# Reordering the preparation stage of a fused attention and mixture kernel

**Trace summary.** One profiled execution on the slowest core, in us unless ns is written; L12 is line 12 of the kernel. 1 busy time (PEld: TensorE's weight loads), 2 busy tenths in 40 slices (PEclk: granted clock), 3 DMA queues, 4 the chain that ended last, 5 costly groups with the idle time before them and its releaser, 6 DMA issues.

```text
span 248.1 us, 4021 instructions
## 1 busy us (share of the span) xinstructions
PE 232.7 (94%) x1355; PEld 157.3 (63%) x1355; DVE 177.5 (72%) x514; ACT 118.0 (48%) x240; POOL 123.4 (50%) x173
## 2 busy tenths in 40 slices
PE   7769999999999999999999999999999999999993
PEld 2339877778888788788745555545554453666542
DVE  2996674587888768988679998899988995117033
ACT  2137853321202212000566666666666578785830
POOL 8168981876898947746142701537005370263100
PEclk9979999999999999999999999999999999999999
DMA  6913039997750799500000003950000000000102
GB/s 187 413 50 159 3 63 208 269 188 128 141 155 4 124 134 141 145 14 0 3 1 0 0 8 46 148 69 1 7 3 0 0 3 7 0 3 24 61 3 86
DMA packets 6990, 18.59 MB, mean 75 GB/s; under 512 B 1708, under 2 KB 2220, under 8 KB 6068
## 3 DMA queue, kind: packets, MB, share of 16 engines
q1 hardware_dynamic: 6376, 17.60, 32.3%
q10 hardware_dynamic: 592, 0.71, 0.9%
HBM read 10.77 MB, written 1.08 MB: 48 GB/s over the span
## 4 chain that ended last, share of the span: by engine, by line
PE 54%; DVE 19%; POOL 7%; ACT 6%; issue 5%; DMA 4%; SPq 4%; DVEq 0%; ACTq 0%
PE banks L1149 12%; PE banks L1078 11%; PE banks L1132 10%; PE banks L1053 9%; DVE banks L844 5%; PE banks L1093 5%; DVE mx L839 4%; ACT prob L642 3%; PE banks L1168 3%; DMA k_stack<-kT_hi 2%; DMA xs<-in_x 2%; PE banks L1035 2%; SPq L334 2%; ACT act_t L620 1%; POOL q_stack L471 1%
## 5 line engine op out<-in xcount | busy, mean ns | idle before, releaser
L642 ACT ACTIVATE prob<-banks 128x512 f32<-128x512 f32 (+2 forms) x160 | 76.9, 560 | 31.0 <-PE banks L1132 30.7
L1053 PE MATMUL banks<-k_stack,q_stack 128*128 128x512 f32 (+3 forms) x192 | 62.3, 355 | 2.0 <-DVE mx L839 1.2
L844 DVE CUSTOM_DVE_ANT_0 banks<-banks,mask_w 128x128 f32<-128x128 f32 (+3 forms) x128 | 59.5, 513 | 4.2 <-PE banks L1053 3.7
L504 POOL TENSOR_SCALAR_AFFINE_SELECT prob<-prob 128x256 f32<-128x256 f32 x64 | 25.3, 406 | 71.5 <-ACT prob L642 70.9
L1132 PE MATMUL banks<-q_stack,k_stack 128*128 128x512 f32 (+2 forms) x160 | 58.5, 404 | 0.0
L1132 PEld LDWEIGHTS banks<-q_stack,k_stack 128*128 128x128 f32 x160 | 28.6, 188 | 31.2 <-ACT prob L642 22.5
L839 DVE TENSOR_REDUCE mx<-banks 128x1 f32<-128x512 f32 x64 | 41.3, 683 | 5.5 <-PE banks L1053 5.4
L1149 PE MATMUL banks<-prob,v_aug 128*32 128x512 f32 (+3 forms) x384 | 40.9, 497 | 1.5 <-ACT prob L642 1.1
L1053 PEld LDWEIGHTS banks<-k_stack,q_stack 128*128 128x128 f32 x192 | 34.8, 188 | 10.8 <-DVE mx L844 3.4
L620 ACT ACTIVATE act_t<-banks 128x512 f32<-128x512 f32 x16 | 9.6, 598 | 46.4 <-PE banks L1078 46.3
L487 POOL TENSOR_TENSOR act_lo<-act_t,act_hi 128x512 fp32r<-128x512 f32 x15 | 19.4, 1291 | 15.6 <-DVE act_hi L827 15.6
(11 more groups left out here) (156 smaller groups left out, 337.3 us busy)
## 6 DMA issues: line engine op xcount, KB each, us to landing
cwb<-cw_scratch SPq DMA_DIRECT2D x16, 256.0 KB, 4.8
eraw<-in_w_exp SPq DMA_DIRECT2D x4, 768.0 KB, 7.5
q_stack<-qT_hi SPq DMA_DIRECT2D x16, 128.0 KB, 4.6
k_stack<-kT_hi SPq DMA_DIRECT2D x16, 128.0 KB, 4.9
xs<-in_x SPq DMA_DIRECT2D x1, 1024.0 KB, 4.9
q_stack<-qT_lo SPq DMA_DIRECT2D x8, 128.0 KB, 4.5
k_stack<-kT_lo SPq DMA_DIRECT2D x8, 128.0 KB, 5.6
xs<-in_x SPq DMA_DIRECT2D x3, 256.0 KB, 5.0
```

The costliest lines, as they stand in the source:

```text
L504: pool.affine_select(out=part, in_=part, compare_op=ALU.is_ge, fill=0.0, base=0, pattern=[[0, 2], [1, P]], channel_multiplier=-1).then_inc ...
L642: nc.scalar.activation(prob[n % 3][:, heads[0]:heads[-1] + 1, 0:w], STB[s % 4][:, 0:len(heads) * w].rearrange("p (h q) -> p h q", h=len(he ...
L844: ins = nc.vector.tensor_tensor_reduce(src, src, mask_w[:, HALF - w:HALF], 1.0, MASKED, ALU.add, ALU.max, mx[g % 2][:, piece, slot(hh), qt ...
L1053: ins = nc.tensor.matmul(max_bank(g, i)[:, j * wc:(j + 1) * wc], qst[g % 3][:, slot(hh), qt * P:(qt + 1) * P], kst[g % 3][:, hh // 2, k0:k ...
```

**Starting point.**

| what | value |
|---|---|
| time, median of 3 executions (lowest, highest) | 249.54 us (249.46, 249.88) |
| the profiled execution, time | 249.83 us |
| the profiled execution, span | 248.1 us |
| granted TensorE clock, mean over the span | 0.992 |
| TensorE busy | 232.7 us, 94% |
| VectorE busy | 177.5 us, 72% |
| ScalarE busy | 118.0 us, 48% |
| GpSimd busy | 123.4 us, 50% |

**Reference program.**

```python
xn = (x - mean(x)) / sqrt(var(x) + 1e-5)
# attention: ws = sqrt(w_std), wr = sqrt(w_rec); use_ra = w_rec > 0.1
Qf = concat([ws * Q_std, where(use_ra, wr * K_low, ws * Q_low)])
Kf = concat([ws * K_std, where(use_ra, wr * Q_low, ws * K_low)])
attn = softmax(causal(Qf @ Kf.T / sqrt(16))) @ V @ W_proj.T
# mixture
router_in = norm_w * xn * rsqrt(mean(xn * xn) + 1e-6)
probs = softmax(router_in @ router_w.T)
topw, topi = top_k(probs, 2);  topw /= sum(topw)
cw = zeros(1024, 8).at[topi].add(topw)
y = sum over e of cw[:, e] * ((silu(xn @ gate_w[e]) * (xn @ up_w[e])) @ down_w[e]) * 4
out = x + attn + y
```

**Modification.** Values of half 0 come ahead of the transposes of half 1 on TensorE and ScalarE. VectorE takes all four low parts of x first, in the order `LOW_ORDER`, and between those of half 0 and those of half 1 it does `weigh`, the deviations and the normalization of half 1. The subtraction that makes the low part of the value weights goes from GpSimd to VectorE. On GpSimd the multiplication by `k_low` now comes behind the wait for the normalization, and the clear of `q_stack1` ahead of the splits of experts 0 and 1. SyncE's queue takes the high parts of q and k as soon as these are made and the low parts after them, and issues one weight row ahead of the k copies and two behind them. Maxima start in unit 2. The steps of the routing are attached to two q/k units where they were attached to three.

```diff
 MAX_COST = [64 + len(u[5]) * u[3] for u in MAXU]
-MIX_FIRST = 3
+MIX_FIRST = 2
 TAIL = 3
 MIX_MAX = [range(0)] * MIX_FIRST + spread(MAX_COST, [1] * (len(MIXU) - TAIL - MIX_FIRST))
 ATT_SLOTS = [u[3] + 128 for u in ATTU]
...
         rank = sb("rank", [P, TT, E])
         lg, ex, hot1, hot2, pri = (sb(n, [P, TT, E]) for n in ("lg", "ex", "hot1", "hot2", "pri"))
         top, wsum = sb("top", [P, TT]), sb("wsum", [P, TT])
-        cw = sb("cw", [P, TT, E])
+        cw, rest = sb("cw", [P, TT, E]), sb("rest", [P, TT, E])
         mx = [sb(f"mx{b}", [P, 2, GH, TT]) for b in range(2)]
         negm = [[sb(f"negm{b}{i}", [GH * TT, P], F32R) for i in range(2)] for b in range(2)]
...
         out_six = sem("out_six")
-        PREP = [("x", c, hf) for hf in range(2) for c in range(CC)] + [("v", t) for t in range(TT)] \
+        PREP = [u for hf in range(2) for u in [("x", c, hf) for c in range(CC)] + [("v", 4 * hf + t) for t in range(4)]] \
             + [("qk", b, hf) for b in (0, 1, 2) for hf in range(2)] + [("cw", hf) for hf in range(2)] \
             + [("qk", 3, hf) for hf in range(2)]
         unit = {u: i for i, u in enumerate(PREP)}
         LAST_X, LAST_V = unit[("x", CC - 1, 1)], unit[("v", TT - 1)]
-        FIRST_SPLITS = (("v", 5), ("v", 7))
-        ROUTE_AT = [unit[("qk", 0, 0)], unit[("qk", 0, 1)], unit[("qk", 1, 0)]]
+        FIRST_SPLITS = (("v", 7), ("qk", 0, 0))
+        ROUTE_AT = [unit[("qk", 0, 0)], unit[("qk", 0, 1)]]
+
+        LOW_ORDER = sorted((u for u in PREP if u[0] != "cw"), key=lambda u: u[0] != "x")
         def lows(i):
-            return sum(u[0] != "cw" for u in PREP[:i + 1])
+            return LOW_ORDER.index(PREP[i]) + 1
         block = ctx.enter_context(nc.Block())
...
                 sp.dma_start(cwb[f % 3][:, :], src.partition_broadcast(P)).then_inc(cwb_in[f % 3], 16)
             sp.wait_ge(stack_set, 2)
-            sp.wait_ge(prep_lo, lows(unit[("qk", 1, 1)]))
-            for i in range(3):
+            sp.wait_ge(prep_hi, unit[("qk", 1, 1)] + 1)
+            for i in (0, 1):
                 for r in range(2):
                     load_q(0, i, r)
+            sp.wait_ge(prep_lo, lows(unit[("qk", 1, 1)]))
+            for r in range(2):
+                load_q(0, 2, r)
             sp.wait_ge(cw_out, 16)
-            for f in range(3):
-                spread_weight(f)
-            sp.wait_ge(prep_lo, lows(unit[("qk", 3, 1)]))
-            for i in range(3):
+            spread_weight(0)
+            sp.wait_ge(prep_hi, unit[("qk", 3, 1)] + 1)
+            for i in (0, 2):
                 for r in range(2):
                     load_k(0, i, r)
+            sp.wait_ge(prep_lo, lows(unit[("qk", 3, 1)]))
+            for r in range(2):
+                load_k(0, 1, r)
+            for f in (1, 2):
+                spread_weight(f)
             for f in range(3, len(MIXU)):
                 spread_weight(f)
                 if f == 3:
...
             pool.wait_ge(few_in, 16)
             pool.tensor_tensor(wvr_raw[:, :, C:C + E], wvr_raw[:, :, C:C + E],
                                few[:, 2 * H:].unsqueeze(2).broadcast_to([P, CC, E]), ALU.mult).then_inc(wv_set, 1)
-            pool.wait_ge(wv_hi, 1)
-            pool.tensor_tensor(wT[1][:, :, 2 * C:], wvr_raw[:, :, :], wT[0][:, :, 2 * C:], ALU.subtract).then_inc(wv_lo, 1)
             def spread_heads(v, n):
...
             made = [act_t[c][:, :].rearrange("p (k h r d) -> p k h r d", k=2, h=H, r=2) for c in range(CC)]
             for c in range(CC):
                 pool.tensor_tensor(made[c][:, :, :, 0, :], std_part[c], spread_heads(k_std, 2), ALU.mult)
+                pool.wait_ge(xn_done, TT)
                 pool.tensor_tensor(made[c][:, :, :, 1, :], low_part[c], spread_heads(k_low[:, :], 2), ALU.mult)
-                pool.wait_ge(xn_done, TT)
                 for kind in range(2):
                     ins = pool.tensor_tensor(swapped[:, c, kind], low_part[c][:, 1 - kind],
                                              k_swap[:, :].unsqueeze(2).broadcast_to([P, H, R]), ALU.mult)
...
                 pool.tensor_tensor(egu[e % 2][1][:, :], eraw[:, e % 4, 0:2 * C], egu[e % 2][0][:, :], ALU.subtract)
                 pool.tensor_tensor(edn[e % 3][1][:, :], eraw[:, e % 4, 2 * C:3 * C], edn[e % 3][0][:, :],
                                    ALU.subtract).then_inc(ew_lo, 1)
+            for k in range(4):
+                pool.memset(qst[1][:, k, :].bitcast(F32), 0.0)
             split_expert(0)
             split_expert(1)
-            for k in range(4):
-                pool.memset(qst[1][:, k, :].bitcast(F32), 0.0)
             ones_stack(1)
             for c in range(2):
                 pool.wait_ge(pj_hi, c + 1)
...
             nc.scalar.activation(root[:, 0:4], veps[:, 0:4], ACT.Sqrt).then_inc(root_done, 1)
             act.wait_ge(wv_set, 1)
             nc.scalar.activation(wT[0][:, :, 2 * C:], wvr_raw[:, :, :], ACT.Copy).then_inc(wv_hi, 1)
-            act.wait_ge(var_done, 2)
-            nc.scalar.activation(root[:, 4:8], veps[:, 4:8], ACT.Sqrt).then_inc(root_done, 1)
             def split_expert(e):
...
                 if i == LAST_X + 1:
                     act.wait_ge(rvar_done, 1)
                     nc.scalar.activation(rroot[:, :], rveps[:, :], ACT.Sqrt).then_inc(rroot_done, 1)
-                if u in (("v", 0), ("v", 3)):
-                    c = u[1] // 3
+                if u in (("v", 4), ("v", 6)):
+                    c = u[1] // 2 - 2
                     act.wait_ge(weff_done, c + 1)
                     nc.scalar.activation(wT[0][:, c, 0:2 * C], act_t[c][:, :], ACT.Copy).then_inc(wqk_hi, 1)
                 act.wait_ge(prep_mm, i + 1)
...
                     for src, dst in prep_views(u, b):
                         ins = nc.scalar.activation(dst[0], src, ACT.Copy)
                     ins.then_inc(prep_hi, 1)
+                if u == ("x", CC - 1, 0):
+                    act.wait_ge(var_done, 2)
+                    nc.scalar.activation(root[:, 4:8], veps[:, 4:8], ACT.Sqrt).then_inc(root_done, 1)
                 if u in FIRST_SPLITS:
                     split_expert(FIRST_SPLITS.index(u))
                 if u in (("qk", 1, 0), ("qk", 1, 1)):
...
             def route_second():
-                dve.wait_ge(ex_done, 1)
-                chain(nc.vector.scalar_tensor_tensor(lg[:, :, :], hot1[:, :, :], MASKED, lg[:, :, :], ALU.mult, ALU.add))
-                chain(nc.vector.tensor_reduce(top[:, :], lg[:, :, :], AX, ALU.max))
-                chain(nc.vector.tensor_tensor(pri[:, :, :], lg[:, :, :], wide(top), ALU.is_equal))
+                chain(nc.vector.scalar_tensor_tensor(rest[:, :, :], hot1[:, :, :], MASKED, lg[:, :, :], ALU.mult, ALU.add))
+                chain(nc.vector.tensor_reduce(top[:, :], rest[:, :, :], AX, ALU.max))
+                chain(nc.vector.tensor_tensor(pri[:, :, :], rest[:, :, :], wide(top), ALU.is_equal))
                 chain(nc.vector.tensor_tensor(pri[:, :, :], pri[:, :, :], rank[:, :, :], ALU.mult))
                 chain(nc.vector.tensor_reduce(top[:, :], pri[:, :, :], AX, ALU.max))
                 chain(nc.vector.tensor_tensor(hot2[:, :, :], pri[:, :, :], wide(top), ALU.is_equal))
             def route_third():
+                dve.wait_ge(ex_done, 1)
                 chain(nc.vector.tensor_tensor(hot1[:, :, :], hot1[:, :, :], hot2[:, :, :], ALU.add))
                 chain(nc.vector.tensor_tensor(ex[:, :, :], ex[:, :, :], hot1[:, :, :], ALU.mult))
                 chain(nc.vector.tensor_reduce(wsum[:, :], ex[:, :, :], AX, ALU.add))
...
             measure(2)
             deviations(0)
             norm(range(TT // 2))
-            weigh()
             chain(measure(3))
             gather(1)
-            deviations(1)
-            norm(range(TT // 2, TT))
-
-            for i, u in enumerate(PREP):
+            dve.wait_ge(wv_hi, 1)
+            nc.vector.tensor_tensor(wT[1][:, :, 2 * C:], wvr_raw[:, :, :], wT[0][:, :, 2 * C:], ALU.subtract).then_inc(wv_lo, 1)
+
+            for u in LOW_ORDER:
+                i = unit[u]
                 b = bank[i % 8]
-                if u[0] == "cw":
-                    continue
                 if u == ("x", 0, 1):
                     router_square()
                 if u == ("v", 0):
+                    router_rms()
+                if u == ("v", 6):
                     dve.wait_ge(consts, 3)
                     nc.vector.tensor_reduce(top_half[:, :], identf[:, :].rearrange("p (h d) -> p h d", h=GH)[:, :, 0:HD],
                                             mybir.AxisListType.XY, ALU.add).then_inc(top_set, 1)
-                    router_rms()
-                if u in (("v", 1), ("v", 5)):
-                    c = u[1] // 4
+                if u in (("v", 4), ("v", 7)):
+                    c = u[1] // 7
                     dve.wait_ge(wqk_hi, c + 1)
                     nc.vector.tensor_tensor(wT[1][:, c, 0:2 * C], act_t[c][:, :], wT[0][:, c, 0:2 * C],
```

(24 more changed lines are left out.)

**Estimate beforehand.** From 18 us TensorE's stream bounds the kernel: its start, work and holes. Landing at 46.9 plus 4.3 less 48.6 gave +2.6 us, less about 0.5: 251.6 us predicted, 8 times in 10 between 249.0 and 253.8.

**Outcome.** The kernel now needs 2.4% more time.

The kernel after takes 255.68 us (median of 4, 255.19 to 255.84), the kernel before 249.50 us (249.30 to 249.88): ratio 1.0243, 95% interval 1.0224 to 1.0261, so 6.2 us slower. All ratios and intervals here leave out one execution of 258.18 us (maxima from unit 2 alone in the kernel before), which ran in a second, slower state.

A forecast was written before the change was run, and what follows sets the result against it.

The forecast's parts named there:

- Front: On TensorE in the preparation: values of half 0 fill a hole, bringing the q/k products about 1.3 us sooner.
- Late clear: GpSimd's chain waits for the later second normalization, so stack_set reaches 2 near 35.2 us, not 33.86; SyncE waits for it.
- Hole at unit 2: TensorE reaches the maxima in unit 2 near 42.3 us and idles about 4.6 us, with 4.3 us of work left behind.
- The last k copy then lands near 46.9 us: On SyncE's queue: two 256 KB weight rows behind the k copies save 2.5 to 3 us; landing was 48.60 before.
- The weight rows, taken only as a relief: Two weight rows of 256 KB go behind the k copies, estimated only to save 2.5 to 3 us of queue time.
- The sum: The end moves by 46.9 + 4.3 - 48.6 = +2.6 us, less about 0.5 us that may be returned.
- the more even spread of maxima: In the mixture, maxima spread over 11 units may return about 0.5 us.
- The predicted way to the other side: Copies land by 43 us, the front's gain survives, about 248.3 us; faster by over 0.2% was given 0.18.

**Why the prediction was right in its direction and wrong in size.**

The main cause is the hand-over from preparation to mixture. The change makes TensorE reach it 1.8 us sooner and asks for the stacks a unit earlier, while the list of SyncE that delivers stacks and weight rows starts 1.37 us later (35.23 for 33.86 us) and has two of the weight rows moved back. TensorE stands there for 6.53 us, at unit 2, and goes on at half clock. With the maxima moved to unit 2 alone, the kernel before took 254.1 us for 249.5; with weight rows 1 and 2 behind the k copies alone, 252.2 for 250.0; with the q copies released early, the rows ahead of the k copies again and the maxima from unit 4, the changed kernel took 248.4 for 250.0. These losses overlap: setting the maxima back to unit 3 alone left 254.1 of 255.7 us, since the late rows then held TensorE instead.

- **Front.** Predicted: q/k products about 1.3 us sooner. Measured: 1.8 (22.74 for 24.53 us).
- **Late clear.** Predicted: GpSimd's chain ends near 35.2 us, and SyncE waits for it. Measured: 35.21, copies from 35.23. The steps are those named (normalization behind the low parts, then products, clears, splits and ones in series), but that the number is so close is partly luck: the normalization ended at 17.03 us and not at 17.4, and one weight product on GpSimd took 1.14 us where its fellow took 0.72, which made up for it. With the q copies released from this wait the changed kernel took 252.9 us, 2.8 less.
- **Hole at unit 2.** Predicted: a wait for the stacks of about 4.6 us, with 4.3 us of unit 2 left behind it. The wait came at that place and was 6.53 us. The mechanism holds.
- **The step that failed: "The last k copy then lands near 46.9 us".** It landed at 48.92. The term for two weight rows taken out of the queue's way was put at 2.5 to 3 us, from no row named; at 199 GB/s, the mean of that stretch before, their 0.52 MB would take 2.6. From first issue to last landing it was 48.92 - 35.23 = 13.7 us after and 48.60 - 33.86 = 14.7 before: 1.0 us saved. With rows 1 and 2 moved behind the k copies alone, in the kernel before, it was 14.0: 0.8 us saved.
  - SyncE issues one transfer per 0.6 us, so the last k copy was issued only at 43.15 us (43.26 before), and it landed 5.8 us behind that (5.3 before).
  - The DMA engines were busy for 0.97 of the time from 36 to 49 us, so what they spend on each packet (a piece of a transfer) counts. The two rows are 256 packets of 2 KB, and these took 0.135 us on average before: on 16 engines 2.2 us in all. But the 192 packets of 8 KB that make up the six q and six k copies took 0.76 us on average after and 0.65 before, which gives 1.3 of the 2.2 back. With the rows moved behind alone, in the kernel before, they took 0.76 as well. Why they became slower is open.
  - Transfers issued behind the k copies do move before the last of these has landed: 2.24 MB moved from 35 to 49 us, while the twelve copies and one row are 1.84 MB. The Trainium skill, "DMA: Bandwidth & Descriptors", section "Queues, rings and completion order", says that a copy is split over up to 16 engines, each with its own ring taken in order. These numbers agree with that: a place behind in SyncE's list is not a place behind on every engine. This does not explain the shortfall, though, as it was so before too: 2.97 MB moved from 33.8 to 48.7 us, while the twelve copies and three rows are 2.36.
- **The missing term.** No price for the clock stood in the sum. The hole took TensorE to half clock until after 53 us; with the hole filled by spare matmuls the time was 1.9 us lower (253.8 for 255.7). The Trainium skill, "TensorE: Matmul & The Clock Gate", section "What's actually happening", has the clock gated to half for an idle array. The rows here agree (0.50 of full).
- **The weight rows, taken only as a relief.** The prediction put their move on the gain side. Alone, in the kernel before, it cost 2.2 us, since units 1 and 2 need them as early as TensorE needs the stacks. In the changed kernel most of this seems to hide behind the hole at unit 2: with the maxima from unit 3, where that hole is gone, the rows back ahead of the k copies took the time from 254.1 to 251.7.
- **The sum.** Predicted +2.6 - 0.5 = +2.1 us. With the measured landing it is 0.3 + 4.3 = 4.6, and with the clock 6.5; measured was 6.2. Of the 4.1 us between 251.6 predicted and 255.7 measured, the landing is thus 2.0 and the clock 1.9. What is left for the more even spread of maxima, about 0.3 us, lies within the intervals, and no run shows this term. The 4.3 us rest on a wait of 0.6 us ahead of the first maxima before, which was that of TensorE's weight load; its matmuls, 0.23 us apart elsewhere, stood about 0.3 us there, so 4.5 is the better reading. The predicted way to the other side (copies landing by 43 us) did not occur: even with the q copies released 4.6 us earlier, the last k copy landed at 47.4.

Open: how much of the 1.6 us gained with all the hand-overs set back (248.4 for 250.0) is the preparation's own, why the copies' packets became slower, and why the clock held through one hole of 2.8 us.

**What to carry to other kernels.**

When a change brings a consumer forward, list what it consumes and the time at which each input lands, with the in-order list that issues it; a lead in front was worth nothing here while that list started later. Undo the parts of a change together as well as singly: two late inputs hide behind one hole, and setting one right only shows the other. Price a hole on TensorE with the slow matmuls behind it, not by its length alone.

**What the runs showed of the hardware.**

The granted clock did not follow the length of the hole simply. In the hole of 6.53 us TensorE stopped at 42.4 us, and the clock held 1.00 until 47 and then fell. With the q copies released early TensorE stopped at 43.2, and the clock fell before 45 (0.89 over 44 to 45 us, then 0.50). With maxima from unit 3 alone TensorE stood for 3.2 us, was at work again before 47 us, and only then fell to 0.50, from 48 to 51 us. With the weight rows ahead of the k copies as well it stood for 2.8 us and kept 1.00. In the 3.2 us case the slow matmuls lie behind the wait, so the cost of a hole has to be looked for in the stretches after it as well.

The small copies into the stacks (128 KB) took 5.0 to 5.8 us from issue to landing for k in the kernel after, and 4.7 to 5.3 before, though SyncE was done with each in about 0.6 us.
